# Batch 0's attention rows by selection products instead of a DRAM round trip, and scatters moved into the following batch

**Profile.** The page is one execution under the profiler, slowest core; times in us unless marked ns, Lnnn a source line. Parts: engine busy times, 40 slices in busy tenths (PEclk is TensorE's granted clock), DMA queues, the critical chain, the costliest instruction groups (busy, mean ns, idle before and its releaser), DMA issues. The chain is left out here.

```text
span 699.7 us, 14462 instructions
## 1 busy us (share of the span) xinstructions
PE 559.1 (80%) x4926; PEld 320.7 (46%) x4928; DVE 449.5 (64%) x1306; ACT 332.8 (48%) x721; POOL 240.9 (34%) x299
## 2 busy tenths in 40 slices
PE   1889734058789988988998998988988975799994
PEld 1456522034345455454454554455454543466662
DVE  6286833057787787787788788788787233255552
ACT  1324813014466566566565565575565610244441
POOL 6554225020220433343243252253151122155553
PEclk9997855555999999999999999999999989799997
DMA  6700000501403204205205105005100406233330
GB/s 177 266 8 1 1 0 30 64 4 34 66 2 66 35 2 95 35 2 102 29 10 100 23 16 104 12 25 94 14 32 1 123 31 152 65 105 100 102 97 11
DMA packets 38184, 39.13 MB, mean 56 GB/s; under 512 B 6572, under 2 KB 33225, under 8 KB 38114
## 3 DMA queue, kind: packets, MB, share of 16 engines
q1 hardware_dynamic: 34066, 30.98, 20.6%
q0 software_dynamic: 3040, 6.32, 2.8%
q10 hardware_dynamic: 1008, 0.92, 0.6%
HBM read 25.45 MB, written 13.46 MB: 56 GB/s over the span
## 5 line engine op out<-in xcount | busy, mean ns | idle before, releaser
L812 ACT ACTIVATE stage<-bank 128x512 f32<-128x512 f32 x320 | 183.3, 596 | 120.6 <-PE bank L1388 119.8
L1388 PE MATMUL bank<-k,q 48*128 48x128 bf16 (+3 forms) x512 | 128.2, 319 | 51.5 <-DMA k<-k_parts 25.1
L1388 PE MATMUL bank<-q,k 50*128 50x384 bf16 (+3 forms) x512 | 123.6, 309 | 0.6 <-ACT stage L812 0.6
L1110 DVE TENSOR_REDUCE rowmax<-bank 128x1 f32<-128x512 f32 x128 | 84.6, 683 | 50.8 <-PE bank L1388 50.6
L1115 DVE TENSOR_REDUCE blocks<-bank 128x4 f32<-128x512 f32 x128 | 85.9, 685 | 34.1 <-PE bank L1388 32.5
L1388 PEld LDWEIGHTS bank<-k,q 48*128 48x128 bf16 x512 | 35.0, 95 | 131.5 <-DVE blocks L1115 45.5
L1705 PE MATMUL bank<-stage,vv 128*32 128x512 f32 (+3 forms) x1024 | 89.3, 445 | 0.0
L1388 PE MATMUL bank<-causal,identb 64*128 64x256 bf16 (+1 forms) x320 | 76.3, 240 | 0.0
L1388 PE MATMUL bank<-causal,pick 64*128 64x128 bf16 (+1 forms) x320 | 76.2, 240 | 0.0
L1388 PE MATMUL bank<-causal_t,pick 64*128 64x128 bf16 (+1 forms) x320 | 74.0, 233 | 0.0
L1388 PE MATMUL bank<-causal_t,identb 64*128 64x256 bf16 (+2 forms) x320 | 73.8, 233 | 0.0
(11 more groups left out here) (250 smaller groups left out, 1191.8 us busy)
## 6 DMA issues: line engine op xcount, KB each, us to landing
q<-q_parts SPq DMA_DIRECT2D x96, 64.0 KB
stage<-expert_rows SPq DMA_DIRECT2D x47, 128.5 KB, 2.1
gate_up<-in_gate_up SPq DMA_DIRECT2D x1, 4096.0 KB, 13.6
q_parts<-qt SPq DMA_DIRECT2D x8, 384.0 KB, 2.7
k<-k_parts SPq DMA_DIRECT2D x96, 32.0 KB
xres<-in_x SPq DMA_DIRECT2D x8, 256.0 KB, 3.8
expert_rows<-pad_rows SPq DMA_DIRECT2D x10, 128.5 KB, 4.1
q<-shift_t SPq DMA_DIRECT2D x64, 4.0 KB
```

Of the source, the lines that this page charges most:

```text
L812: a.activation(w_ring[u][:], SCB[score_bank(par, kv, u)][:], ACT.Exp).then_inc(s["exp_done"], 1)
L1110: v.tensor_reduce(most[:, r, j, qtile:qtile + 1], filled[:], AX, ALU.max).then_inc(s["max_done"], 1)
L1388: mm = lambda o, l, r, start=True, stop=True: t.matmul(o, l, r, start=start, stop=stop)
```

**Old kernel.**

- median of 3 runs: 704.43 us
- profiled execution, its own time: 701.46 us
- its span in the profile: 699.7 us
- TensorE busy: 559.1 us (80%), mean granted clock 0.894
- VectorE busy: 449.5 us (64%)
- ScalarE busy: 332.8 us (48%)
- GpSimd busy: 240.9 us (34%)
- scatters of token rows, L632: 32, of 972 ns each on GpSimd (median)

**Computes.**

```python
# layer 1: 16 query heads, 4 key heads, head width 8
q = rope((x @ Wqa @ Wqb).reshape(b, s, 16, 8)); k, v = split(x @ Wkva @ Wkvb); k = rope(k)
scores = einsum('bqhd,bkhd->bhqk', q, repeat(k, 4)) * 8 ** -0.5
w = softmax(where(causal, -inf, scores)); x = x + (w @ v) @ Wout + bout
# then: 16 experts, top 1
logits = norm(x) @ w_router.T; e = argmax(logits)
x = x + shared(norm(x)) + expert[e](sigmoid(logits[e]) * norm(x))
```

**Modification.** For batch 0 the store to DRAM and the loads back are gone. Instead two matrices of zeros and ones, `sel_q` and `sel_k`, are made in the setup, and in the head TensorE multiplies them with `qt` and `kt`: for each key head three products with three matrices accumulated for each of two query slots, and one product for the keys, 7 in all, into banks 2 to 5. ScalarE copies the results into `q8` and `k8` (VectorE the first key head's keys). The key heads 0, 1, 2, 3 are done behind SPLITB of batch 0 and T2, QKV0, QKV1 of batch 1. The counts of stores and loads of even batches are one lower. Batches 1 to 7 go through DRAM as before.

The scatters of batch b-1, issued in body b at (kv, u) = (3, 6), (3, 7), (3, 8), (3, 8), are now issued in body b+1 at (0, 2), (0, 5), (0, 8), (1, 1); those of batch 6 behind the last body.

```diff
--- before.py
+++ after.py
@@ -98,14 +98,14 @@
  'SPLITB': [('SPLITB', 0)],
  'T2': [('T2', 0)],
  'T3': [('T3', 0)]}
-POOL_STEPS = {'DOWN': [('SCATTER0', 2), ('SCATTER1', 3), ('SCATTER2', 4), ('SCATTER3', 4)],
- 'OUTP': [('NORM3', 8)],
+POOL_STEPS = {'OUTP': [('NORM3', 8)],
  'QKV0': [('ADD', 1), ('REST', 3), ('LOW', 4)],
  'QKV1': [('ADD', 0), ('REST', 1), ('LOW', 3)],
  'ROUTER': [('EXPERT_IN', 4)],
  'Y': [('NORM2', 5), ('XBIAS', 11)]}
 
 
+SCATTER_AT = {(0, 2): 0, (0, 5): 1, (0, 8): 2, (1, 1): 3}
 AV_AT = {9: [(0, 0)], 1: [(1, 1), (1, 3)], 3: [(1, 2)]}
 AV_COPY_AT, CLIP_AT, VALUES_AT = 3, (0, 6), (0, 4)
 PRE_PIECES = ("Y", "T2", "QKV0", "QKV1", "SPLITA", "SPLITB", "CT", "UP0", "UP1")
@@ -141,11 +141,25 @@
         ("T2", 1), ("QKV0", 1), ("QKV1", 1)]
 
 HEAD_MAX = {("T2", 1): range(0, 4), ("QKV0", 1): range(4, UNITS)}
+SELECT_AT = {("SPLITB", 0): 0, ("T2", 1): 1, ("QKV0", 1): 2, ("QKV1", 1): 3}
 HEAD_USES = len(HEAD) + 1
 FIRST_PRE, FIRST_POST = plan(False, True)[1]["pre"], plan(False, True)[1]["post"]
 TAIL = ["OT", "OUTP", "T3", "ROUTER", "RANK", "DOWN"]
 PADS_SP = 9
 WARM_NORM, WARM_SLOT = 16, 24
+
+
+def stores(b):
+
+    return b // 2 + b % 2
+
+
+def rows_copied(item):
+
+    kv, i = divmod(item, 3)
+    if kv == 0:
+        return (1, None, 2)[i]
+    return 4 * kv - 2 + (1, 3, 4)[i]
 
 
 def pre_use(b, n):
@@ -237,6 +251,7 @@
         turned = sb("turned", [P, 2800])
         setup_tile, output_tile = carve(turned), carve(turned)
         two = range(2)
+        sel_q, sel_k = sb("sel_q", [P, 4, 3, P], BF16), sb("sel_k", [3 * KC, KVH, P], BF16)
         ident, identb = sb("ident", [P, P]), sb("identb", [P, P], BF16)
         pick = sb("pick", [P, P], BF16)
         causal = [sb(f"causal{i}", [P, P], BF16) for i in range(3)]
@@ -358,7 +373,7 @@
             a_stats2 a_rstd2 a_zn a_zt_ps a_zt a_zmax zlim_part zlim_row zlim_one zlim_all zlim
             pre_full pre_free post_full post_free
             zclip x2 arg2 arg3 a_arg a_arg2 xbias rstd2 centred2 xn2_ready rope_mul v_ready rope_add part_hi rest_lo part_mid part_lo
-            parts_stored0 parts_stored1 parts_loaded0 parts_loaded1
+            sel_zero sel_ready first_ps first_rows first_keys parts_stored0 parts_stored1 parts_loaded0 parts_loaded1
             max_ps max_done max_joined shift_split shift_loaded0 shift_loaded1
             score_ps exp_done av_ps av_copied o_rden stats3 rstd3 centred3 xn3_ready
             route score_tanh expert_in tanh_g place_ready numbered
@@ -415,13 +430,14 @@
 
                 sp.wait_ge(s["pre_free"], bank_uses("SPLITB", b))
                 st, ld = s[f"parts_stored{par}"], s[f"parts_loaded{par}"]
-                sp.wait_ge(ld, 24 * 16 * past)
+                if stores(b) > 1:
+                    sp.wait_ge(ld, 24 * 16 * (stores(b) - 1))
                 sp.dma_start(q_d[par].rearrange("c p t -> p c t"), qt[:]).then_inc(st, 16)
                 sp.dma_start(k_d[par].rearrange("c p t -> (c p) t"), kt[:]).then_inc(st, 16)
                 if not isinstance(b, int) or b >= 2:
 
                     sp.wait_ge(s["score_ps"], KVH * UNITS * (b - 1))
-                sp.wait_ge(st, 32 * past + 32)
+                sp.wait_ge(st, 32 * stores(b))
                 for r in two:
                     q_half = q_d[par].rearrange("c (j r d) t -> r c d j t", r=2, d=HD)[r]
                     for g, (qp, kp) in enumerate(SPLITS):
@@ -441,7 +457,6 @@
                     at = HALF * r + SHIFT_ROW
                     sp.dma_start(q8[par][at:at + 2, 2 * kv:2 * kv + 2, :], shift_t[g][GRP * TILES * r:GRP * TILES * (r + 1)]).then_inc(ld, 16)
 
-            parts_to_rows(0, 0, 0)
             shift_to_rows(0, 0, 0, 0)
 
             def body(b, par, past, nxt=True):
@@ -648,6 +663,8 @@
                 before_prev = past + par - 1 if not isinstance(past, int) or prev else 0
                 for kv in range(KVH):
                     for u in range(UNITS):
+                        if (kv, u) in SCATTER_AT and b >= 2:
+                            down_scatter(b - 2, par, SCATTER_AT[kv, u])
                         if (kv, u) == VALUES_AT and nxt:
                             values(b + 1, 1 - par, bank_uses("QKV1", b + 1))
                         for step, name, off, _ in steps.get((kv, u), ()):
@@ -659,8 +676,6 @@
                                 norm2(b + 2)
                             elif step == "XBIAS":
                                 xbias(b + 2)
-                            elif step.startswith("SCATTER"):
-                                down_scatter(b - 1, 1 - par, int(step[7]))
                             else:
                                 {"ADD": add, "REST": part_rest, "LOW": part_low}[step](b + 2, int(name[3]))
 
@@ -669,6 +684,8 @@
                 body(i * 2 + 1, 1, i)
                 body(i * 2 + 2, 0, i + 1)
             body(B - 1, 1, B // 2 - 1, nxt=False)
+            for j in range(TILES):
+                down_scatter(B - 2, 0, j)
             pool.wait_ge(s["arg3"], 2 * B)
             root(rs3[:, 1], rs3[:, 0], "rstd3")
             expert_in(B - 1, 1, B // 2 - 1)
@@ -696,6 +713,18 @@
             act.wait_ge(s["w_small"], 64)
             act.wait_ge(s["const_dve"], 7)
             a.activation(small[0:NSPLAT, 0:1], logs[:], ACT.Exp, scale=-2.0).then_inc(s["s_act"], 1)
+
+            act.wait_ge(s["sel_zero"], 2)
+            act.wait_ge(s["ident_ready"], 11)
+            blocks_of = lambda t: t.rearrange("p v (r s d) -> p v r s d", r=2, d=HD)
+            for g, (qp, kp) in enumerate(SPLITS):
+                for h in two:
+                    rows_h = slice(HALF * h, HALF * h + HALF)
+                    a.copy(blocks_of(sel_q[rows_h, :, qp, :])[:, :, :, g, :], identb[rows_h, rows_h].rearrange("p (v r d) -> p v r d", v=4, r=2))\
+                     .then_inc(s["sel_ready"], 1)
+                key = identb[0:3 * KC, 0:3 * KC].rearrange("p (v d c) -> p v d c", d=HD, c=3)[:, :, :, kp]
+                for r in two:
+                    a.copy(blocks_of(sel_k[:])[:, :, r, g, :], key).then_inc(s["sel_ready"], 1)
 
             act.wait_ge(s["s_pe1"], 11)
             for dst, src in ((wvt[:], bank[0][:, 0:128]), (splat_t[:], bank[0][:, 128:192]),
@@ -766,8 +795,8 @@
             def split_a(b, n, par, past):
                 act.wait_ge(s["pre_full"], n + 1)
 
-                if not isinstance(b, int) or b > 0:
-                    act.wait_ge(s[f"parts_stored{1 - par}"], 32 * (past + par))
+                if b > 1:
+                    act.wait_ge(s[f"parts_stored{1 - par}"], 32 * stores(b - 1))
                 a.copy(qt[:, 0:2], PREB[:].bitcast(BF16).rearrange("p (c t) -> p c t", c=2)).then_inc(s["pre_free"], 1)
 
             def split_b(b, n):
@@ -811,7 +840,22 @@
                     act.wait_ge(s["av_ps"], 4 * (g - 1) + used)
                 a.activation(w_ring[u][:], SCB[score_bank(par, kv, u)][:], ACT.Exp).then_inc(s["exp_done"], 1)
 
+            def first_rows(kv):
+
+                for i in range(3):
+                    item = 3 * kv + i
+                    act.wait_ge(s["first_ps"], item + 1)
+                    if i != 1:
+                        a.copy(q8[0][:, 2 * kv + i // 2], bank[2 + item % 4][:]).then_inc(s["first_rows"], 1)
+                    elif kv > 0:
+                        act.wait_ge(s["const_pool"], 20)
+                        for r in two:
+                            part = slice(HALF * r, HALF * r + SHIFT_ROW)
+                            a.copy(k8[0][part, kv], bank[2 + item % 4][part, :]).then_inc(s["first_rows"], 1)
+
             for n, (name, b) in enumerate(HEAD):
+                if (name, b) in SELECT_AT and name[0] == "Q":
+                    first_rows(SELECT_AT[name, b])
                 if name == "T2":
                     t2(b, n)
                 elif name in ("QKV0", "QKV1"):
@@ -821,6 +865,8 @@
                     split_a(b, n, b % 2, 0)
                 elif name == "SPLITB":
                     split_b(b, n)
+                if (name, b) in SELECT_AT and name[0] != "Q":
+                    first_rows(SELECT_AT[name, b])
             ct(0, 0, HEAD_USES - 1, 0)
 
             def body(b, par, past, prev=True, nxt=True):
@@ -922,6 +968,8 @@
             v.memset(small[:], 0.0).then_inc(s["const_dve"], 1)
             for i in two:
                 v.memset(blocks[i][:], MASKED).then_inc(s["const_dve"], 1)
+            v.memset(sel_q[:], 0.0).then_inc(s["sel_zero"], 1)
+            v.memset(sel_k[:], 0.0).then_inc(s["sel_zero"], 1)
             dve.wait_ge(s["const_dve"], 7)
 
 
@@ -1231,6 +1279,12 @@
                 elif name in ("QKV0", "QKV1"):
                     qkv(b, n, int(name[3]), 0)
                     qkv(b, n, int(name[3]), 1)
+                elif name == "SPLITB":
+                    dve.wait_ge(s["first_ps"], 2)
+                    dve.wait_ge(s["const_pool"], 20)
+                    for r in two:
+                        part = slice(HALF * r, HALF * r + SHIFT_ROW)
```

(30 more changed lines are left out.)

**Forecast.** The prediction took TensorE to bound the kernel around the change, idle for 22.6 us in the attention stage's head. Its terms summed as 704.4 - 12.4 (head) - 1.5 (clock and wait), scatters 0, to 690.5 us, range 684 to 698.

**Effect.** Run time went down by 1.6%.

The changed kernel takes 694.25 us (median of 10 runs, 686.38 to 699.75) against 704.14 us (median of 10 runs, 699.63 to 707.4); the ratio is 0.9842, 95% interval 0.9800 to 0.9884. Measured again with other executions it was 695.51 against 707.3 us, ratio 0.9837 (0.9775 to 0.9898). It is faster by about 1.6%, 10 to 12 us by the medians. The ratios leave out a kernel's longest executions, so they needn't equal the ratio of the medians.

What follows compares the result with a forecast made beforehand.

Steps and rivals of the forecast that it cites:

- The price of the products: Head of the attention stage: first maximum product at 126.5 us, 16.4 us earlier; 12.4 us left at the first score product.
- the later two groups: Group 2, before the last six maximum units, takes 3 us back; group 3, mostly hidden behind the shift's work, costs 1 us.
- The clock and the next wait: After the head: earlier clock rise gains 3 us, longer TensorE wait for batch 1's rows takes some back; 1.5 us net.
- The scatters: Moved into the next batch's row store and load time, where GpSimd has idle time: 0, give or take 3 us.
- The risk that was named: Spread scatters delay row loads past slack by 2.5 us in seven batches; about 709 us; slower by over 1%: 0.04.
- The total: Whole kernel: 690.5 us, range 684 to 698; chance of faster by over 1% 0.83, within 1% 0.13.

**Why the prediction was right in the total, and which step failed.**

**The main cause.** TensorE no longer waits 22.6 us for batch 0's query and key rows to go to DRAM and back. It makes them itself with 28 products, and the first maximum product starts at 127.2 instead of 142.9 us. The selection products alone, with the scatters left in their old place, take 692.66 us against 704.96, ratio 0.9875 (0.9812 to 0.9937), so they carry the effect; the whole change has 0.9842 (0.9800 to 0.9884).

**The price of the products: right.** The prediction took 0.41 us for a product of 512 columns at the clock of this stage, put 14 of them and the transposes between them ahead of the first maximum product, and had it at 126.5 us. It came at 127.2, in a trace whose copy to `kt` ended 0.8 us later than before (0.6 us earlier in a second pair of traces, of both kernels once more). That is 7.2 us behind this copy, where 7.3 was predicted. The Trainium skill, in "TensorE: Matmul & The Clock Gate", section "Wait — 56ns, not 53.3ns?", puts the start-to-start time of products at N divided by 1.2 GHz while the clock is low, 426.7 ns for 512 columns; the trace agrees, as the group of three that starts at 120.06 us ends at 121.52, 1.46 us for two such steps and one product of 0.61 us. For the later two groups 4 us were predicted; the stretch from the first maximum product to the first score product grew by 4.2 us (21.7 to 25.9). At the first exponential the changed kernel is ahead by 11.5 us (165.4 to 153.9), and by 11.9 us in the second pair; 12.4 were predicted.

**The clock and the next wait: wrong, in sign.** The prediction expected the earlier rise of the clock to be worth 3 us of work and the longer wait for batch 1's rows to take back half of that, 1.5 us net to the good. The clock did rise 12.7 us earlier (172.4 to 159.7), but after the same work: 7.0 us behind the first exponential before, 5.8 us after, and 7.1 and 8.1 us in the second pair. Batch 0's first key head took 11.0 us before and 10.7 us after, and 11.0 us in both of the second pair, so the rise was worth 0.3 us at most. The wait grew by 4.5 and 5.2 us (2.5 to 7.0, 1.7 to 6.9), and around it the clock was at half speed for 13.7 us (from 173.4 to 187.1), against 3.4 us before (from 189.5). It had fallen 2.6 us before TensorE stopped, so the wait didn't make it fall. From the first exponential of batch 0 to that of batch 1 the changed kernel takes 5.6 us more (46.2 to 51.8), 8.7 us more in the second pair. So about half of the 11.5 us (5.6), and 8.7 of the 11.9 us in the second pair, was given back at the first place where the same kind of load is awaited again. With 20 of batch 1's 24 loads taken away, no wait for them is left, the stretch takes 44.6 us (44.7 in the kernel before with the same loads taken away), and the median is 687.84 us, 6.4 us below the changed kernel's. By the ratios to the kernel before, 0.9810 (0.9749 to 0.9870) against 0.9842 (0.9800 to 0.9884), this last gain isn't clear of noise.

The prediction saw this wait in the trace of before, but let it grow by no more than what the faster clock would bring forward; it took the length of the loads themselves as fixed. It wasn't: batch 1's loads took 13.5 to 14.8 us in three traces where batch 0's had gone through DRAM ahead of them, and 18.8 to 19.5 us in three traces where they were the first such loads of the program. In the two pairs the loads grew by 4.3 and 6.0 us, which is about what the wait grew by. Why the loads are slower without those of batch 0 ahead of them isn't settled. Batch 0's own loads, the first ones there, took 19.0, 18.3 and 16.2 us. And the issue of batch 1's 24 loads went differently: from the first to the last it took 10.2 to 10.5 us where the loads were short, with pauses in between, and 8.0 us where they were long. Whether wider spacing shortens the loads, or both come from something else, no run tests.

**The scatters: no effect alone; beside the selection products it stays open.** The prediction put them at 0, give or take 3 us. With the scatters alone moved the kernel takes 700.53 us against 704.96, ratio 0.9983 (0.9943 to 1.0023), and the loop from batch 1 to batch 7 takes 307.5 us in both traces. The risk that was named, row loads delayed past their slack by 2.5 us in each of seven batches, did not show at that size: about 100 packets of the scatters fall into the loads of each of the batches 3 to 7, and all waits of TensorE for transfers from 200 to 560 us sum to 2.6 us (0.2 before) in one pair of traces and 1.4 us (0.9 before) in the other. With the selection products and the scatters left in place no such wait is seen there. The loop took 310.7 and 309.8 us in the changed kernel, against 307.5 and 309.8 us before, so a cost of up to 3 us beside the selection products is possible and not shown. An effect of up to 0.6% to the good can't be excluded by the times either.

**The total: right, and partly by luck.** 690.5 us was predicted, 694.25 measured, a gain of 9.9 us instead of 13.6. The profiled executions' spans differ by 3.9 and 4.8 us only. The steps add up to these: 11.5 us gained up to the first exponential, 5.6 lost in batch 0, 3.2 lost in the loop and 1.2 gained behind it in one pair; 11.9 gained, 8.7 lost, 0 and 1.7 gained in the other. But the medians differ by 9.9 and 11.8 us. So 6 to 7 us of the medians are located in no trace: both traced executions of the changed kernel took longer than its median (by 4.4 and 1.5 us), and both of the kernel before took less than its median (by 2.7 us and, in the second pair, 5.5). The mean clock over the runs was higher in the changed kernel (median 0.897 and 0.899, against 0.892 and 0.893). Between its two extreme runs, 686.38 us at 0.909 and 699.75 us at 0.889, 0.020 of clock goes with 13.4 us, so 0.005 would be 3.4 us by this estimate; that this is where they lie is argued, not shown.

**What to carry to other kernels.**

Here a stall of 22.6 us at the head of a pipeline was filled with products, and the kernel got 10 to 12 us back. When you price such a change, ask first which wait of the same kind stands next behind it, and whether its length in the profile depended on the one that is taken away. An overlap read from one trace is not a constant; here the next loads took 13.5 to 14.8 us with like loads ahead of them and 18.8 to 19.5 us without, in three traces each. Where the gain moves with the clock, compare stretches counted from the same product, not from the start of the program.

**What the runs showed of the hardware.**

The same 24 row loads took from 13.5 to 19.5 us, at about the same busy share of the DMA engines (0.50 from 170.9 to 188.5 us before, 0.54 from 159.4 to 181.3 us after, over store and loads). A program's first round took 16.2 to 19.5 us in six traces, the round of batch 1 that follows one of batch 0 13.5 to 14.8 us in three, and later rounds in the loop of these six 13.7 to 18.9 us. In the rounds of 13.5 to 14.8 us the 24 issues were 10.2 to 10.5 us apart from first to last; in the first rounds, 7.9 to 8.0 us.

The clock stayed at its lower level, 1.2 GHz, from 84.6 to 159.7 us in the changed kernel, although TensorE was busy for 23.2 of the 25.9 us from 127.2 to 153.1; filling the stall with products did not bring the upper level back before the score products began. The clock also fell without a long pause of TensorE: at 173.4 us, after 13.7 us in which TensorE was busy for 10.84 and never idle for more than 1.0 us at a time, and 2.6 us before the long wait began.
